# Bulk transfers of a graph kernel: x and a third of the slot clearing on SyncE's queue during the turning of the lists, the other x four tiles a step

## The chip, the cores and the metric

One core of one Trainium2 chip runs the whole kernel. The metric is the device time of one execution in microseconds. The core has five engines (TensorE, here PE; VectorE, DVE; ScalarE, ACT; GpSimd, POOL; SyncE, SP), which run their own instruction streams and meet at semaphores, and 16 DMA engines, which all DMA queues share: SP's, ACT's and POOL's.

## The reference

The inputs are x (12500 x 256), 212500 edges sorted by dst (src, dst) and their weights, and the parameters of two layers. What is computed:

```python
h = layernorm(x) @ W                       # W 256 x 256
# src is the row that receives, dst the row that is read (edge_row=src, edge_col=dst)
agg = segment_sum(h[dst] * edge_weight[:, None], src, 12500)
x = x + agg + bias
xn = layernorm(x)
weights = xn @ wr + br
sel = top-k of weights, 6249 rows
y = (gelu(xn[sel] @ w1 + b1) @ w2 + b2) * weights[sel]
out = x + xn + scatter(y at sel)           # the second layer's reference returns processed + xn
```

The change touches the first layer alone.

## The kernel before, in words

x is held in SBUF as 98 tiles of 128 rows (`base`, 128 KB a tile), and the aggregate is added into it. The edges are cut into runs of 1024, two runs a step, 26 steps a part, four parts (k = 0 to 3), 104 steps in all.

`prepare` (lines 350 to 530) is the first block. SP loads the three lists of edges into the last 32 tiles of `base`, used as scratch (LISTS = 32), then tiles 0 to 3 of x, and after POOL's constants it clears the first rows of the last tile's slots (lines 400 to 405). DVE converts the lists, PE turns them in 64 transposes, ACT copies them to `edges`; then the first two pairs of tiles are normalised and multiplied by W. The block ends when all engines have ended it.

`spread` (from line 533) does the edges. For each run SP loads 128 rows of h from `first` on (`window`, L659) and the edges' places in it, broadcast to all partitions (`rel`, L661), in `load_run`. DVE makes the one-hot `pick` from rel (L713), PE multiplies it with the window (L867), ACT scales each message by its weight into `msg` (L929), and POOL scatters 128 messages at a time by an indirect DMA into `space` in HBM (L1005), 16 of them a step. A message's row is the target tile's slots plus its rank among that tile's messages of the part, which DVE and PE count (L707, L771, L774, L779, L849, L853, with ACT's L910 between them). During the next part, the slots of each target tile are read back and summed by one-hot products.

The slots must hold zeros where no message will come. Each target tile has 640 main slots and shares 28 tiles' worth of spare slots (`EXTRA`) a part; the first 416 (FLOOR) of the main ones are always filled, except in the last tile. So `clear_space` (line 330) writes zeros over slots 416 to 639 of n tiles ("buckets") in one DMA from SBUF (L336), with two rows of 1028 bytes to a piece; the spare slots go with one row a piece. In part 0 ACT issues the clearing of space 0 at the end of each step: ten buckets in steps 0 to 8, the last eight and all the spare slots in step 9; from step 11 on it clears space 1, eight buckets a step. POOL waits at step 10 for all clears of space 0, since only from there on can ranks pass 416, and at step 0 for those of the last tile.

Beside the edges, part 0 also makes h: in each of steps 0 to 23 two pairs of tiles of x are normalised (`node_sums`, `node_shifts`, `node_normal`), turned, multiplied by W and stored to HBM, by SP (`node_store`, L321). The first windows need only the first rows of h. x comes in pieces: tiles 0 to 3 in `prepare`; tiles 4 to 7 and 8 to 15 on SP's queue at the start of `spread`, behind the first two runs (L694); tiles 16 to 39, 40 to 65 and 66 to 97 on ACT's queue, issued at the end of steps 0, 1 and 9 behind that step's clearing (L956, L959). DVE waits for them in `node_parts`. The last 32 tiles can be loaded only when the lists have been read.

The order of the work is written out by hand: each engine runs through `steps`, which unrolls the first and last steps and makes loops (Fori) of steps 2 to 8 and 11 to 22 in part 0; the body's j says which of these it is, q is the step, bt the group of four chunks in it. A queue's DMAs start in the order of issue, an engine that can't issue does nothing else.

Of the kernel before, what the change touches and what calls it, by code (L numbers as in the profile page):

```python
# [5 lines left out]
P = 128  # L6
# [20 lines left out]
MAIN = 5  # L27
# [2 lines left out]
FLOOR = 416  # L30
EARLY = 2
LISTS = 32

PAIRS = ((0, 0), (0, 1), (1, 0))

# [85 lines left out]
def build(nc, x, src, dst, wgt, W, bias, wr, br, w1, b1, w2, b2, out):  # L121
# [39 lines left out]
    with ExitStack() as whole:  # L161
        def sem(name):
            return whole.enter_context(nc.semaphore(name))

        def sb(ctx, name, shape, dt=F32):
            return ctx.enter_context(nc.sbuf_tensor(name, shape, dt))

        kit.sem, kit.sb = sem, sb
        kit.ident = sb(whole, "ident", [P, P])
        kit.lower = sb(whole, "lower", [P, P])  # L170
        kit.before = sb(whole, "before", [P, P], BF16)
        kit.ones = sb(whole, "ones", [P, P])
        kit.ones_b = sb(whole, "ones_bf", [P, P], BF16)
        kit.row = sb(whole, "row", [P, P])
        kit.col = sb(whole, "col", [P, 1])
        kit.eps = sb(whole, "eps", [P, 1])
        kit.b1_sb = sb(whole, "b1_sb", [P, KH])
        kit.b2_sb = sb(whole, "b2_sb", [P, D])
        kit.wr_sb = sb(whole, "wr_sb", [P, D])
        kit.br_sb = sb(whole, "br_sb", [P, 1])  # L180
        kit.wts = sb(whole, "wts", [P, NT])
        kit.consts_ready = sem("consts_ready")
        kit.weights_loaded = sem("weights_loaded")
        kit.held = sem("held")


        kit.kept_row = sb(whole, "kept_row", [P, (SG + 2) * TG], I32)
        with ExitStack() as middle:
            kit.base = sb(middle, "base", [P, NT, D])
            with ExitStack() as edge_ctx:  # L190
                kit.tag_row = sb(edge_ctx, "tag_row", [P, PARTS, P])
                kit.bias_sb = sb(edge_ctx, "bias_sb", [P, D])
                kit.zero = sb(edge_ctx, "zero", [P, 2 * kit.ROWLEN])
                kit.first_row = sb(edge_ctx, "first_row", [P, P])
                kit.first_row_r = sb(edge_ctx, "first_row_r", [P, P], F32R)
                kit.limit = sb(edge_ctx, "limit", [1, PARTS, NT])
                kit.edges = sb(edge_ctx, "edges", [P, Q + 1, STEP_RUNS, NFIELD, CH])
                kit.window_row = sb(edge_ctx, "window_row", [1, Q + 1, STEP_RUNS], I32)
                kit.stats = sb(edge_ctx, "stats0", [P, 2, 6])
                kit.mv = sb(edge_ctx, "mv0", [P, 2, 2, 2])  # L200
                kit.std = sb(edge_ctx, "std0", [P, 2, 2])
                kit.shift = sb(edge_ctx, "shift0", [P, 2, 2])
                held = sb(edge_ctx, "held_rows", [P, 4 * MAIN * kit.ROWLEN])
                kit.rows = held[:].rearrange("p (b e) -> p b e", b=4)
                kit.W_sb = held[:, 0:KD * D].rearrange("p (k d) -> p k d", k=KD)
                kit.hs = held[:, 512:512 + 4 * D].rearrange("p (b t d) -> p b t d", b=2, t=2)
                kit.xn = held[:, 1536:1536 + 2 * D].rearrange("p (t d) -> p t d", t=2)
                kit.xT = held[:, 2048:2048 + KD * 2 * P].rearrange("p (k e) -> p k e", k=KD)
                kit.mv_ready = sem("mv0_ready")
                kit.std_ready = sem("std0_ready")  # L210
                kit.root_inverted = sem("root0_inverted")
                kit.stats_ready = sem("stats0_ready")
                kit.shift_ready = sem("shift0_ready")
                kit.xn_made = sem("xn0_made")
                kit.xT_turned = sem("xT_turned")
                kit.xT_copied = sem("xT_copied")
                kit.h_done = sem("h_done")
                kit.h_copied = sem("h_copied")
                kit.bias_added = sem("bias0_added")
                kit.h_stored = [sem(f"h_stored{i}") for i in range(2)]  # L220
                kit.x_loaded = [sem(f"x_loaded{i}") for i in range(6)]
                kit.last_cleared = sem("last_tile_cleared")
                kit.any_wide = sb(edge_ctx, "any_wide", [1, 1])
                kit.flag = sb(edge_ctx, "flag", [1, 1], I32)
                kit.tail_cleared = [sem(f"tail_cleared{i}") for i in range(2)]
                kit.space_cleared = [sem(f"space_cleared{i}") for i in range(2)]
                prepare(nc, kit)
                spread(nc, kit)
                finish(nc, kit)
            with ExitStack() as after:  # L230
                w1_parts = sb(after, "w1_parts", [P, 2, KD, H], F32R)
                w2_parts = sb(after, "w2_parts", [P, 2, KH, D], F32R)
                kit.w1_parts, kit.w2_parts = w1_parts, w2_parts
                choose(nc, kit)
                ffn(nc, kit)
# [88 lines left out]
def tile_rows(a, g, tiles=TG, step=TG * P):  # L324

    return a[bass.ds(g * step, tiles * P), :].rearrange("(t p) d -> p t d", p=P)
# [13 lines left out]
def prepare(nc, kit):  # L340
# [8 lines left out]
    with ExitStack() as c:  # L349
# [44 lines left out]
        def _(sp):  # L394
            for a, t, loaded in ((dst, dst_i, dst_loaded), (src, src_i, src_loaded), (wgt, wgt_f, wgt_loaded)):
                sp.dma_start(t[0:1, 0, :], a[0:E1].rearrange("(o e) -> o e", o=1)).then_inc(loaded, 16)
                sp.dma_start(t[0:1, 1, :], a[E1 - OVER:2 * E1 - OVER].rearrange("(o e) -> o e", o=1)).then_inc(loaded, 16)
                for q0, q1 in ((1, 8), (8, Q)):
# [2 lines left out]
            sp.dma_start(base[:, 0:2 * EARLY, :], x[0:2 * EARLY * P, :].rearrange("(t p) d -> p t d", p=P)  # L401
                         ).then_inc(kit.x_loaded[0], 16)
            sp.wait_ge(consts_ready, CONSTS)
            clear_space(sp, kit, 0, NT - 1, 1, 0, 2 * P, kit.tail_cleared[0])
            clear_space(sp, kit, 0, NT - 1, 1, 2 * P, FLOOR - 2 * P, kit.tail_cleared[0])

# [112 lines left out]
def spread(nc, kit):  # L519
# [5 lines left out]
    with ExitStack() as c:  # L525
# [121 lines left out]
        def _(sp):  # L647
# [28 lines left out]
            def body(k, j, q):  # L676
# [3 lines left out]
                for bt in range(GROUPS_A_STEP):  # L680
                    for item in items(k, j, q, bt):
                        load_rows(k, *item)
                    if bt == 0 and not (k == 0 and j == 0):
                        load_run(k, q, 1)
                    if bt == 2 and not (j == 25 and k == PARTS - 1):
                        load_run(k if j < 25 else k + 1, q + 1, 0)
                    if k == 0 and bt % 2 == 1 and node_lives(j, q, bt, 2):
                        p, b = node_slot(j, q, bt)
                        node_store(kit, sp, p - 2, b)

            load_run(0, 0, 0)
            load_run(0, 0, 1)
            for i, (t0, t1) in enumerate(((2 * EARLY, 4 * EARLY), (4 * EARLY, 4 * EARLY + 8))):
                sp.dma_start(base[:, t0:t1, :], kit.x[t0 * P:t1 * P, :].rearrange("(t p) d -> p t d", p=P)  # L694
                             ).then_inc(kit.x_loaded[1 + i], 16)
            steps(sp, body)

        @block.vector
        def _(dve):
# [40 lines left out]
            def node_parts(j, q, bt):  # L740
                if bt % 2 == 0:
# [2 lines left out]
                        dve.wait_ge(kit.x_loaded[1], 16)  # L744
                    if j == 1 and bt == 0:
                        dve.wait_ge(kit.x_loaded[2], 16)
                    if j == 9 and bt == 0:
                        dve.wait_ge(kit.x_loaded[4], 16)
                    if node_lives(j, q, bt, 0):
                        node_sums(kit, dve, p, b)  # L750
                else:
# [2 lines left out]
                        node_shifts(kit, dve, p, b)  # L754
                    if j < 24 and node_lives(j, q, bt, 1):
                        add_bias(p - 1)
                    if j == 1 and bt == 3:
                        dve.wait_ge(kit.x_loaded[3], 16)
                    if j == 10 and bt == 3:
                        dve.wait_ge(kit.x_loaded[5], 32)  # L760

            def add_bias(p):
                dve.wait_ge(kit.xn_made, p + 1)
# [140 lines left out]
        def _(act):  # L904
# [28 lines left out]
            def body(k, j, q):  # L933
# [7 lines left out]
                    if k == 0 and j < 24:  # L941
                        node_parts(j, q, bt)
                if k == 0 and j < 9:
                    clear_space(act, kit, 0, 10 * q, 10, FLOOR, MAIN * P - FLOOR)
                if k == 0 and j == 9:
                    clear_space(act, kit, 0, 90, NT - 90, FLOOR, MAIN * P - FLOOR)
                    clear_space(act, kit, 0, kit.extra0[0], EXTRA, MAIN * P, P)
                if k == 0 and j == 11:
                    clear_space(act, kit, 1, (q - 11) * 8, 8, FLOOR, MAIN * P - FLOOR)
                if k == 0 and j == 23:  # L950
                    clear_space(act, kit, 1, 96, 2, FLOOR, MAIN * P - FLOOR)
                    clear_space(act, kit, 1, kit.extra0[1], EXTRA, MAIN * P, P)
                if k == 0 and j in (0, 1, 9):
                    n = {0: 0, 1: 1, 9: 2}[j]
                    t0, t1 = ((16, 40), (40, NT - LISTS), (NT - LISTS, NT - 1))[n]
                    act.dma_start(base[:, t0:t1, :], kit.x[t0 * P:t1 * P, :].rearrange("(t p) d -> p t d", p=P)  # L956
                                  ).then_inc(kit.x_loaded[3 + n], 16)
                    if n == 2:
                        act.dma_start(base[0:kit.LAST, NT - 1, :], kit.x[N - kit.LAST:N, :]).then_inc(kit.x_loaded[5], 16)  # L959
                if k == 0 and j == 24:  # L960
                    clear_space(act, kit, 1, NT - 1, 1, 0, 2 * P, kit.tail_cleared[1])
                    clear_space(act, kit, 1, NT - 1, 1, 2 * P, FLOOR - 2 * P, kit.tail_cleared[1])
# [24 lines left out]
        def _(pool):  # L987
            def body(k, j, q):
                if j == 0 and k < 2:
                    pool.wait_ge(kit.tail_cleared[k], 32)  # L990
                if k == 0 and j == 10:
                    pool.wait_ge(kit.space_cleared[0], 16 * 11)
                if j == 0 and k > 0:
                    pool.wait_ge(kit.space_cleared[k % 2], 16 * {1: 14, 2: 12, 3: 15}[k])
                if j == 0 and k >= 2:
                    pool.wait_ge(agg_done, ITEMS * (k - 1))
                for bt in range(GROUPS_A_STEP):
# [830 lines left out]
```

## Time and profile before

| what | value |
|---|---|
| median of 3 runs | 2960.9 us (2959.52 to 2969.81) |
| the profiled execution | 2965.41 us |
| its span, first to last instruction | 2963.5 us |
| instructions | 50997 |
| moved by DMA | 705.15 MB, 238 GB/s over the span |
| queue 1 (SP) | 384.69 MB |
| queue 0 (POOL's indirect DMAs) | 231.89 MB |
| queue 10 (ACT) | 87.56 MB |

All times in rows are microseconds from the span's start. In a timeline, "SPq" and "ACTq" are issues of DMAs: the duration is that of the issue, not of the transfer. What stands in brackets is how long the engine was idle before the instruction, and what ended it; "issue" means that nothing the profile shows did. Of DMAs the page gives the time from issue to landing. A row of windows gives, for a stretch, each engine's busy time and instructions, TensorE's granted clock, the mean busy share of the 16 DMA engines, and what they moved.

### The profile page before, as it was taken

Reading aid. Unit: us, or ns where it says so; the run is one execution under the profiler, and the core shown is the slowest. Engines: PE = TensorE matmul, PEld = TensorE weight load, DVE = VectorE, ACT = ScalarE, POOL = GpSimd, SP = SyncE. Lnnn points to the kernel's source line nnn. Section 1 sums busy time; section 2 is a strip of 40 time slices with the busy share of each in tenths; the row PEclk is TensorE's granted clock in tenths of the full one; section 3 lists DMA queues with packets and bytes.
Section 4 is the critical chain, followed back from the end, with each engine's and each line's share of the span. In section 5 each row is a group of like instructions: output and inputs, shape, how many; then the busy total and the mean of one; then the engine's idle time right before and its main releaser. Section 6 shows DMA issues by size and latency. Waiting matters only on the chain. (4 is left out here: it accounts for less than half of the span.)

```text
span 2963.5 us, 50997 instructions
## 1 busy us (share of the span) xinstructions
PE 2514.8 (85%) x12659; PEld 2043.0 (69%) x12659; DVE 1893.3 (64%) x4128; ACT 1054.9 (36%) x3300; POOL 1900.0 (64%) x1848
## 2 busy tenths in 40 slices
PE   4677477767899999899999989999997699539997
PEld 3455355555788778688877767888776588429996
DVE  4455366555677666576766656777665599866664
ACT  3455255544333334333333333333333022122221
POOL 1566377677677767777777777777777155542443
PEclk8899799989999999999999999999999899759999
DMA  4988878799999999699999868999996799721222
GB/s 118 290 240 247 217 240 253 236 245 250 282 281 293 279 276 288 214 294 286 277 283 279 265 218 272 294 286 279 278 270 210 246 353 352 279 96 30 42 45 37
DMA packets 313254, 705.15 MB, mean 238 GB/s; under 512 B 45211, under 2 KB 158508, under 8 KB 312858
## 3 DMA queue, kind: packets, MB, share of 16 engines
q1 hardware_dynamic: 159624, 384.69, 45.5%
q0 software_dynamic: 89264, 231.89, 23.1%
q10 hardware_dynamic: 64279, 87.56, 10.3%
q8 instruction: 36, 0.59, 0.1%
q14 instruction: 51, 0.42, 0.0%
HBM read 378.97 MB, written 325.00 MB: 238 GB/s over the span
## 5 line engine op out<-in xcount | busy, mean ns | idle before, releaser
L1005 POOL DMA_INDIRECT space<-msg,put_row x1664 | 1615.2, 971 | 676.7 <-issue 420.4
L867 PE MATMUL msg_ps<-window,pick 128*128 128x256 f32 x3328 | 818.1, 390 | 142.1 <-ACT msg L929 128.9
L867 PEld LDWEIGHTS msg_ps<-window,pick 128*128 128x128 f32 x3328 | 638.0, 194 | 260.3 <-ACT msg L929 137.2
L877 PE MATMUL agg_ps<-held_rows,hot 128*128 128x256 f32 x2940 | 710.8, 388 | 29.1 <-DVE base L735 29.0
L929 ACT ACTIVATE msg<-msg_ps,cur 128x256 f32<-128x256 f32 x1664 | 648.9, 476 | 1.2 <-PE msg_ps L867 1.0
L877 PEld LDWEIGHTS agg_ps<-held_rows,hot 128*128 128x128 f32 x2940 | 538.5, 191 | 99.4 <-DVE base L735 24.2
L910 ACT ACTIVATE before_sum<-rank_ps 128x98 fp32r<-128x98 f32 x416 | 104.5, 251 | 1025.0 <-PE rank_ps L853 985.3
L771 DVE TENSOR_TENSOR found<-rank_ps,home 128x392 f32<-128x392 f32 x416 | 233.7, 562 | 280.8 <-ACT before_sum L910 279.9
L713 DVE TENSOR_TENSOR pick<-rel,known_ps 128x1024 f32<-128x1024 bf16 x208 | 252.7, 1215 | 145.0 <-DMA rel<-rel_rows 140.0
L779 DVE SCALAR_TENSOR_TENSOR put_row<-edges,rank 128x4 int32<-128x4 f32 x416 | 67.8, 163 | 324.0 <-DMA space<-msg,put_row 303.7
L707 DVE TENSOR_TENSOR home<-edges,known_ps 128x392 bf16<-128x392 f32 x416 | 232.0, 558 | 30.5 <-issue 14.2
L725 DVE TENSOR_TENSOR hot<-held_rows,known_ps 128x640 f32<-128x640 f32 x294 | 239.1, 813 | 17.0 <-DMA held_rows<-space 16.2
L849 PE MATMUL rank_ps<-before_sum,first_row_r 128*128 128x490 f32 x416 | 242.4, 583 | 7.3 <-DVE home L707 7.3
L853 PE MATMUL rank_ps<-home,ones_bf 128*128 128x392 bf16 (+3 forms) x1664 | 246.8, 270 | 0.0
L774 DVE TENSOR_REDUCE rank<-found 128x4 f32<-128x392 f32 x416 | 231.6, 557 | 7.1
L853 PEld LDWEIGHTS rank_ps<-home,ones_bf 128*128 128x128 bf16 x1664 | 164.8, 99 | 70.3 <-issue 1.4
L311 PE MATMUL agg_ps<-held_rows 128*128 128x256 f32 x376 | 111.3, 447 | 101.1 <-ACT held_rows L283 101.1
L1153 PE MATMUL last_agg_ps<-held_rows,last_hot 128*128 128x256 f32 x700 | 162.2, 389 | 34.9 <-DVE last_hot L1337 34.8
L1644 POOL DMA_INDIRECT out<-base,to_row x49 | 78.8, 1609 | 162.0 <-DVE base L1707 150.7
L1153 PEld LDWEIGHTS last_agg_ps<-held_rows,last_hot 128*128 128x128 f32 x700 | 134.2, 194 | 61.1 <-DVE last_hot L1337 41.9
L311 PEld LDWEIGHTS agg_ps<-held_rows 128*128 128x128 f32 x376 | 77.8, 218 | 120.8 <-ACT held_rows L283 109.8
L1210 POOL TENSOR_TENSOR junk<-xn,wr_sb 128x1024 f32<-128x1024 f32 (+1 forms) x25 | 57.8, 2312 | 152.8 <-DVE wts L1272 96.8
(199 smaller groups left out, 2519.7 us busy)
## 6 DMA issues: line engine op xcount, KB each, us to landing
held_rows<-space SPq DMA_DIRECT2D x360, 642.5 KB, 6.7
rel<-rel_rows SPq DMA_DIRECT2D x208, 256.0 KB
window<-h_rows SPq DMA_DIRECT2D x208, 128.0 KB
space<-msg,put_row POOLq DMA_INDIRECT x1664
space<-zero ACTq DMA_DIRECT2D x13, 1799.0 KB, 10.9
more_rows<-space SPq DMA_DIRECT2D x32, 642.5 KB, 6.4
space<-zero ACTq DMA_DIRECT2D x9, 2248.8 KB, 13.7
space<-zero ACTq DMA_DIRECT2D x4, 3598.0 KB, 45.0
```

Source lines behind the costliest of these rows:

```text
L707: vec.tensor_tensor(home[:, bt % 2, :, :], own.unsqueeze(2).to_broadcast([P, BATCH, NT]), row_known.unsqueeze(1).to_broadcast([P, BATCH, N ...
L713: vec.tensor_tensor(pick[:, g, :], rel[:, g, :], col_known.to_broadcast([P, RUN_EDGES]), ALU.is_equal).then_inc(pick_ready, 1)
L725: vec.tensor_tensor(hot[:, ring % 2, :, :] if main else extra_hot[:], tags.unsqueeze(2).to_broadcast([P, m, P]), tag_known.unsqueeze(1).to ...
L771: multiplied = st.mark(vec.tensor_tensor(found[:], rank_ps[bt % 2][:, 0:BATCH, :], home[:, bt % 2, :, :], ALU.mult))
L774: summed = st.mark(vec.tensor_reduce(rank[:], found[:], op=ALU.add, axis=AX.X))
L849: t_.matmul(out[:], lhsT=kit.first_row_r[:], rhs=before_sum[:].unsqueeze(1).to_broadcast([P, BATCH + 1, NT]), start=True, stop=False, skip ...
L853: last = t_.matmul(out[:, i + 1:BATCH + 1, :], lhsT=kit.ones_b[:], rhs=own[:, i:i + 1, :].to_broadcast([P, BATCH - i, NT]), start=False, s ...
L867: last = t_.matmul(msg_ps[half][:, i, :], lhsT=pick[:, g, e0:e0 + P], rhs=window[:, g, :], start=True, stop=True)
L877: last = t_.matmul(agg_ps[ring % 2][:, 0, :], lhsT=hot[:, ring % 2, m, :], rhs=data[:, m, 0:D], start=(m == 0), stop=(m == MAIN - 1))
L929: last = act.activation(msg[:, bt, kk, 0:D], msg_ps[half][:, i, :], ACT.Copy, scale=cur[:, g, WGT, k0 + kk:k0 + kk + 1])
L1005: pool.indirect_dma_start(out=space[k % 2], out_offset=bass.IndirectOffsetOnAxis(ap=put_row[:, bt, kk:kk + 1], axis=0), in_=msg[:, bt, kk, ...
L1153: last = t_.matmul(agg_ps[i % RING][:, 0 if n < NT else m, :], lhsT=hot[:, i % RING, m, :], rhs=data[:, m, 0:D], start=(m == 0 or n >= NT) ...
```

## The change

In `prepare` SP issues, behind the constants, tiles 4 to 15 and tiles 16 to 65 of x in two DMAs, then 30 buckets of space 0 in two DMAs of 15, ahead of the clears of the last tile. ACT clears seven buckets in each of steps 0 to 8 (from bucket 30 on), the last five and the spare slots in step 9. Its three loads of x and the one of the last tile are gone. In their place SP issues three tiles (94 to 96) in step 1, four tiles in each of steps 2 to 8 (66 to 93), each after a wait for the one before, and the last tile's rows in step 9, all in group 3 of the step, behind `load_run` of group 2 and ahead of the store of h. DVE's waits and the counts that POOL waits for follow.

```diff
+CLEARED = 30
...
             sp.wait_ge(consts_ready, CONSTS)
+            for i, (t0, t1) in enumerate(((2 * EARLY, 16), (16, NT - LISTS))):
+                sp.dma_start(base[:, t0:t1, :], x[t0 * P:t1 * P, :].rearrange("(t p) d -> p t d", p=P)
+                             ).then_inc(kit.x_loaded[1 + i], 16)
+            for h in range(0, CLEARED, 15):
+                clear_space(sp, kit, 0, h, 15, FLOOR, MAIN * P - FLOOR)
             clear_space(sp, kit, 0, NT - 1, 1, 0, 2 * P, kit.tail_cleared[0])
             clear_space(sp, kit, 0, NT - 1, 1, 2 * P, FLOOR - 2 * P, kit.tail_cleared[0])
...
+                    if k == 0 and j == 1 and bt == 3:
+                        sp.dma_start(base[:, NT - 4:NT - 1, :], tile_rows(kit.x, NT - 4, 3, P)).then_inc(kit.x_step, 16)
+                    if k == 0 and j == 2 and bt == 3:
+                        sp.wait_ge(kit.x_step, 16 * (q - 1))
+                        hold(kit, sp)
+                        sp.dma_start(base[:, bass.ds(4 * q + (NT - LISTS - 8), 4), :],
+                                     tile_rows(kit.x, 4 * q + (NT - LISTS - 8), 4, P)).then_inc(kit.x_step, 16)
+                    if k == 0 and j == 9 and bt == 3:
+                        sp.dma_start(base[0:kit.LAST, NT - 1, :], kit.x[N - kit.LAST:N, :]).then_inc(kit.x_rest, 16)
                     if k == 0 and bt % 2 == 1 and node_lives(j, q, bt, 2):
                         p, b = node_slot(j, q, bt)
                         node_store(kit, sp, p - 2, b)
...
             load_run(0, 0, 0)
             load_run(0, 0, 1)
-            for i, (t0, t1) in enumerate(((2 * EARLY, 4 * EARLY), (4 * EARLY, 4 * EARLY + 8))):
-                sp.dma_start(base[:, t0:t1, :], kit.x[t0 * P:t1 * P, :].rearrange("(t p) d -> p t d", p=P)
-                             ).then_inc(kit.x_loaded[1 + i], 16)
             steps(sp, body)
...
-                    if j == 9 and bt == 0:
-                        dve.wait_ge(kit.x_loaded[4], 16)
...
-                    if j == 1 and bt == 3:
-                        dve.wait_ge(kit.x_loaded[3], 16)
                     if j == 10 and bt == 3:
-                        dve.wait_ge(kit.x_loaded[5], 32)
+                        dve.wait_ge(kit.x_step, 16 * 8)
+                        dve.wait_ge(kit.x_rest, 16)
...
                 if k == 0 and j < 9:
-                    clear_space(act, kit, 0, 10 * q, 10, FLOOR, MAIN * P - FLOOR)
+                    clear_space(act, kit, 0, 7 * q + CLEARED, 7, FLOOR, MAIN * P - FLOOR)
                 if k == 0 and j == 9:
-                    clear_space(act, kit, 0, 90, NT - 90, FLOOR, MAIN * P - FLOOR)
+                    clear_space(act, kit, 0, 63 + CLEARED, NT - 63 - CLEARED, FLOOR, MAIN * P - FLOOR)
                     clear_space(act, kit, 0, kit.extra0[0], EXTRA, MAIN * P, P)
...
-                if k == 0 and j in (0, 1, 9):
-                    n = {0: 0, 1: 1, 9: 2}[j]
-                    t0, t1 = ((16, 40), (40, NT - LISTS), (NT - LISTS, NT - 1))[n]
-                    act.dma_start(base[:, t0:t1, :], kit.x[t0 * P:t1 * P, :].rearrange("(t p) d -> p t d", p=P)
-                                  ).then_inc(kit.x_loaded[3 + n], 16)
-                    if n == 2:
-                        act.dma_start(base[0:kit.LAST, NT - 1, :], kit.x[N - kit.LAST:N, :]).then_inc(kit.x_loaded[5], 16)
...
                 if k == 0 and j == 10:
-                    pool.wait_ge(kit.space_cleared[0], 16 * 11)
+                    pool.wait_ge(kit.space_cleared[0], 16 * 13)
                 if j == 0 and k > 0:
-                    pool.wait_ge(kit.space_cleared[k % 2], 16 * {1: 14, 2: 12, 3: 15}[k])
+                    pool.wait_ge(kit.space_cleared[k % 2], 16 * {1: 14, 2: 14, 3: 15}[k])
```

## Rows read from the trace of the kernel before

**Rows 1.** The page, busy time of each engine over the span.

```profile
PE 2514.8 (85%) x12659; PEld 2043.0 (69%) x12659; DVE 1893.3 (64%) x4128; ACT 1054.9 (36%) x3300; POOL 1900.0 (64%) x1848
```

**Rows 2.** The waits of POOL (64 to 345 us) and DVE (50 to 345 us).

```profile
POOL space L1005 <- ACT msg L929: 139.4, 30, 57.5
...
DVE pick L713 <- DMA rel<-rel_rows: 34.5, 10, 8.0
```

**Rows 3.** The windows: busy time of each engine, granted clock, DMA share, GB/s.

```profile
core 0: us, PE busy (x) PEld busy (x) DVE busy (x) ACT busy (x) POOL busy (x), PEclk, DMA share, GB/s
...
20.00:49.50 29.50, 15.22 (x88) 13.22 (x88) 7.14 (x19) 13.41 (x27) 0.00 (x0) 0.88 0.08 28
64.50:140.00 75.50, 47.31 (x212) 35.39 (x211) 35.94 (x93) 31.37 (x96) 44.67 (x46) 0.87 0.90 269
140.00:308.00 168.00, 121.45 (x564) 92.46 (x563) 91.29 (x224) 84.82 (x255) 109.38 (x114) 0.93 0.80 240
...
345.00:380.00 35.00, 30.13 (x143) 22.86 (x143) 22.97 (x61) 20.80 (x63) 25.76 (x27) 0.93 0.59 181
380.00:619.00 239.00, 180.91 (x884) 137.97 (x882) 144.14 (x354) 132.08 (x398) 172.78 (x179) 0.96 0.82 244
```

**Rows 4.** The timeline at the end of step 9 and the standstill.

```profile
307.16 1.02 ACTq L336 DMA_DIRECT2D space<-zero  x2
...
308.21 15.95 ACTq L956 DMA_DIRECT2D base<-in_x  x1
308.76 0.97 POOL L1005 DMA_INDIRECT space<-msg,put_row  x1 [0.30 <-issue]
...
324.19 18.40 ACTq L959 DMA_DIRECT2D base<-in_x  x1
...
344.61 0.97 POOL L1005 DMA_INDIRECT space<-msg,put_row  x1 [34.88 <-ACT msg L929]
```

**Rows 5.** The timeline of a step with ten buckets cleared.

```profile
140.63 0.36 ACTq L336 DMA_DIRECT2D space<-zero  x1
...
148.08 0.34 SPq L659 DMA_DIRECT2D window<-h_rows  x1
...
156.69 1.22 DVE L713 TENSOR_TENSOR pick<-rel,known_ps 128x1024 f32<-128x1024 bf16 x1 [2.81 <-DMA rel<-rel_rows]
...
162.65 0.96 POOL L1005 DMA_INDIRECT space<-msg,put_row  x1 [2.33 <-ACT msg L929]
```

**Rows 6.** The page's DMA issues: count, KB each, median us to landing.

```profile
space<-zero ACTq DMA_DIRECT2D x13, 1799.0 KB, 10.9
...
space<-zero ACTq DMA_DIRECT2D x9, 2248.8 KB, 13.7
space<-zero ACTq DMA_DIRECT2D x4, 3598.0 KB, 45.0
```

**Rows 7.** The windows of 4 us in the standstill, columns as in rows 3.

```profile
308.00:312.00 4.00, 2.91 (x16) 2.00 (x14) 0.00 (x0) 0.62 (x2) 1.43 (x2) 0.92 0.99 296
312.00:316.00 4.00, 0.00 (x0) 0.00 (x0) 0.00 (x0) 0.00 (x0) 0.00 (x0) 0.94 1.04 334
...
328.00:332.00 4.00, 0.00 (x0) 0.00 (x0) 0.00 (x0) 0.00 (x0) 0.00 (x0) 0.50 1.09 131
...
336.00:340.00 4.00, 0.00 (x0) 0.00 (x0) 0.00 (x0) 0.00 (x0) 0.00 (x0) 0.50 1.08 347
```

**Rows 8.** The timeline, first loads to first scatter: start, duration, engine, work.

```profile
49.69 0.28 ACT L981 ACTIVATE before_sum<-row 128x98 fp32r<-128x98 f32 x1 [2.69 <-PEq L349]
...
51.06 1.36 SPq L661 DMA_DIRECT2D rel<-rel_rows  x1
...
55.66 1.22 DVE L713 TENSOR_TENSOR pick<-rel,known_ps 128x1024 f32<-128x1024 bf16 x1 [0.61 <-DMA rel<-rel_rows]
...
64.49 1.21 POOL L1005 DMA_INDIRECT space<-msg,put_row  x1 [57.48 <-ACT msg L929]
```

**Rows 9.** The two clears issued at 307 us.

```profile
DMA to landing us min/median/max: 10.9/20.4/29.9
```

More of the change, by code:

```diff
@@ L220, in build @@
                 kit.h_stored = [sem(f"h_stored{i}") for i in range(2)]
-                kit.x_loaded = [sem(f"x_loaded{i}") for i in range(6)]
+                kit.x_loaded = [sem(f"x_loaded{i}") for i in range(3)]
+                kit.x_step = sem("x_step")
+                kit.x_rest = sem("x_rest")
                 kit.last_cleared = sem("last_tile_cleared")
```

## The prediction

> **What bounds the kernel now.** I read the page's busy line first [rows 1]: over the span no engine is near full, so the answer must come stage by stage. The change touches only the part before 680 us, and the waits there come next. POOL, which issues the scatters, waited 139.4 us between 64 and 345 us, nearly all of it for ACT's messages, and DVE waited 34.5 us for the transfer of rel [rows 2]. Then the windows [rows 3]. One indirect DMA keeps POOL busy for 0.97 us and the next follows after 0.30 us (the first POOL row of [rows 4]), 1.275 us in all before rounding, so a step of 16 costs POOL 20.4 us and can't be shorter. POOL's busy time over 0.97 us gives the number of scatters in a window, and 1.275 us for each gives what a free POOL would have needed:
>
> 64.5 to 140 us: 46.1 scatters, 58.7 us needed, 16.8 us lost. This is where 24 and 26 tiles of x (3.1 and 3.4 MB) go down ACT's queue beside the first clears.
> 140 to 308 us: 112.8 scatters, 143.8 us needed, 24.2 us lost in seven steps: 3.4 us a step, with ten buckets cleared in each.
> 308 to 345 us: POOL stands still for 34.9 us [rows 4].
> 380 to 619 us: 178.1 scatters, 227.1 us needed, 11.9 us lost in eleven steps: 1.1 us a step, with eight buckets cleared in each.
>
> So this stage is at POOL's pace, less what the DMA engines take away: their share is 0.80 to 0.90 there. Between 20 and 49.5 us it is 0.08 [rows 3]: while the lists are turned nearly nothing is moved. How a step loses its time is seen in [rows 5]: ACT issues ten buckets at 140.6, SP issues the next window at 148.1, into the middle of that burst (13.7 us to landing, [rows 6]), DVE then waits 2.8 us for rel, and POOL 2.3 us for the message. The standstill is in [rows 4]: ACT's two clears are issued in 1.0 us, but the issue of the last x takes 15.95 us and of its last tile 18.40 us. For 34 us ACT does nothing else, and POOL waits for its message until 344.6.
>
> **Part 1, the start: 15.0 MB move ahead of the first step.** Added to SP's queue in the first block are x tiles 4 to 65 (62 x 128 KB = 8.13 MB) and 30 buckets (224.9 KB each, the 2248.8 KB of [rows 6] over ten: 6.91 MB). SP's own time is free: it has nothing else to do before the block ends. But the first window and rel stand behind all this in the same queue, and the two clears of the tail, for which POOL waits, also. What is moved by 20 us is as before. Then come 8.13 MB of reads at 347 GB/s, the rate of the stretch in which only x was read [rows 7]: 23.4 us; 6.91 MB of zeros at about 300 GB/s, by the 296 of 308 to 312 us, where clears were the bulk [rows 7]: 23.0 us; rel's store and two stores of h, 0.95 MB by the code's shapes, at 300: 3.2 us. The queue is empty at 20 + 49.6 = 70 us. The first pick then starts at about 73 (3 us for the first loads, where [rows 8] show 4.6 us from rel's issue to pick). From pick to the first scatter stay 8.8 us [rows 8]: it moves from 64.5 to 82 us, **17.5 us later**. Bounds: all at 347 gives 78; zeros at 131 GB/s, the worst of [rows 7], take 52.7 us and give 111.
>
> A rule on this: the Trainium skill, DMA: Bandwidth & Descriptors, Anatomy of one DMA, fits a transfer as 2 us plus its bytes at 436 GB/s. By it the 16.0 MB would take 37 us, and the first scatter would come 13 us sooner than I say. No stretch of this trace moved over 347 GB/s in these 4 us windows [rows 7], so I keep the rows' rates.
>
> A row on SP: issues of ACT were held 15.95 and 18.40 us behind some thousand pieces [rows 4]. SP's will be held too. As SP needs only be free by about 66 us, this costs nothing if it is held no longer than the queue takes to drain; if SP is let go only at 70, the block ends there, and by the 14.8 us from the first instruction of the next block, at 49.7, to the first scatter [rows 8] that is 3 us more. The Trainium skill, Perfetto Trace Analysis, DMA Instruction — HWDGE, has an issuing instruction last until all its descriptors are made, which speaks for those 3 us; the trace's held issues fit it.
>
> **Part 2, steps 0 to 9.** Removed: two x loads on ACT's queue (behind which SP's loads shared the engines), and three of ten buckets in each of nine steps. Added: one DMA a step on SP's queue, 512 KB, or 384 in step 1, in seven Fori steps and one other. SP issues it behind the load of the next rel and ahead of a store of h: at about 151 us in the step of [rows 5], when the burst of ACT is over. The store of h is then late by the 1.5 us that 512 KB take; its reader comes a step and a half later. The added wait of SP for the previous x piece is for something issued 20 us before: nothing. Bytes per step are 1574 + 512 = 2086 KB, between the 1799 and 2249 KB whose losses are 1.1 and 3.4 us a step. By bytes it would be 2.6. But the loss is made by the overlap of ACT's burst with the load 7.5 us behind it [rows 5], and seven buckets, landing in about 9.6 us by 13.7 x 7/10, leave it 2 us where ten leave 6. That is nearest to the steps of eight buckets, so I take 1.5 us, 13.5 us for the nine; bounds 0 and 3.4 (0 and 31 us). POOL then ends step 9 at 82 + 203.7 (160 scatters) + 13.5 = 299.2 us, where it was 309.7: **10.5 us gained**, so the late start is more than paid back.
>
> **Part 3, the standstill at step 10.** x is gone from ACT's queue, so ACT is no longer held: two clears issue in 1 us as before, with fewer pieces. What is late next is POOL's own wait at step 10 for all clears of space 0, the spare rows (3598 KB) last. They landed 29.9 us after issue [rows 9], at 337.4, only 7 us before ACT's message. POOL finishes step 9 2.3 us after that issue. Three buckets less (0.69 MB at 296) make it 27.6 us, the loads of the steps that now run on beside it give back about 1: POOL stands 26.3 us in place of 34.9, **8.5 us gained**. Bounds: 4.75 MB at 300 GB/s land in 15.8 us (stand 13.5, gain 21.4); the median of the four such clears, most beside running scatters, is 45.0 [rows 6] (stand 42.7, loss 7.8). I take the value by 29.9, since it is the same clear with POOL as still. When POOL goes on, a whole step of messages is ready; the 1.1 us lost at 345 to 380 [rows 3] are gained.
>
> **Part 4, nothing.** Steps 11 to 25, the later parts and the tail are unchanged, and shift as a whole. The two DVE waits for late x are for pieces landed long before; POOL's larger counts wait for the same events. DVE's 8 us for x at step 1 is in the loss above.
>
> Sum: 10.5 + 8.5 + 1 = 20 us off the profiled 2965.4 (its span is 2963.5) gives 2945.4; that execution lies 4.5 us above the median 2960.9, so the forecast is 2941. About 0.5%, 15 us, is what a measurement of this kernel can tell from no change.
>
> **Rivals.**
> A, the forecast, own range a gain of 8 to 32 us: chance 0.50, of which 0.42 over 15 us.
> B, no change: the x piece collides after all, so that steps of 2086 KB lose as much as those of 2249. Then step 9 ends at 82 + 203.7 + 30.6 = 316.3, 6.6 us late, and 9.5 come back at step 10: 2958. A spare-row clear of 45 us gives 2957. For it speak the bytes, against it the order in [rows 5]. Chance 0.19.
> C, more: the spare rows' zeros go at 300 GB/s once no x is queued behind them. 21.4 + 10.5 + 1 = 33 us: 2928. For it: the rate was 334 and fell to 131 later in the stall [rows 7]. Against: no row shows them alone. Chance 0.18.
> D, ACT is still held, as the spare rows fill its queue and not x: no gain at step 10 but 10.5 before it: 2950. Against it is the 1.02 us issue of both clears. Chance 0.05.
> E, slower: the zeros, written in bulk at the start, go at the 131 GB/s of the stall's worst stretch. The first scatter is at 111, step 9 ends at 328.2, 18.5 us late, POOL's stand keeps its length, 1 us is gained: 2978. It decides from about 138 GB/s downwards. For it speaks that this low came while zeros were written; against it that bursts of whole buckets show 296 and 334. Chance 0.08.
>
> **The numbers.** Faster by over 0.5%: 0.42 + 0.18 = 0.60. Slower by over 0.5%: 0.08. Between: 0.32. The range reaches from a little under C, 2924, over A and D to B, 2962, and leaves out E and the ends of the bounds.
>
> **What would show it.** The first scatter at 80 to 85 us (past 95: E); a DMA share near 1 from 20 to 70 us; POOL's loss from there to the end of step 9 near 13 us (near 30: B); no issue on ACTq over 3 us at step 9, and POOL's longest stand there 24 to 29 us, ended by a DMA to space (under 18: C; near 35 behind ACT: D). A long hold of SP beyond 75 us, or a stall of DVE or PE in the first 50 us for want of instructions or lists, would make it wrong in a way that I have no term for.

## The result and the profile after

Over six runs of each, the changed kernel takes 2944.5 us (2936.3 to 2951.3) against 2962.8: a ratio of 0.9938, 95% interval 0.9922 to 0.9955, or 13 to 23 us less. The profiled execution took 2943.0 us with a span of 2941.2, 22.3 us less than before. "Lost" below means as in the prediction: what POOL took for a stretch beyond 1.275 us a scatter.

**The start.** The timeline of the changed kernel, first SP's issues from 6 us on, then the start of the second block (an issue can be grouped: "x4" took 46.95 us together).

```profile
7.06 12.80 SPq L408 DMA_DIRECT2D base<-in_x  x2
19.90 46.95 SPq L339 DMA_DIRECT2D space<-zero  x4
...
67.27 0.29 ACT L985 ACTIVATE before_sum<-row 128x98 fp32r<-128x98 f32 x1 [17.44 <-PEq L352]
68.91 0.76 SPq L669 DMA_DIRECT2D rel<-rel_rows  x1
...
75.68 1.22 DVE L727 TENSOR_TENSOR pick<-rel,known_ps 128x1024 f32<-128x1024 bf16 x1 [3.07 <-DMA rel<-rel_rows]
...
83.43 1.21 POOL L1009 DMA_INDIRECT space<-msg,put_row  x1 [76.40 <-ACT msg L940]
```

SP is held in its issues until 66.85 us; the others reach the end of the block before and wait for it, so the block ends at 67 where it ended at 49.7 [rows 8]. The first scatter comes 19 us later than before. The windows say what was bought with that:

```profile
20.00:43.00 23.00, 12.26 (x78) 11.21 (x79) 7.88 (x20) 12.28 (x25) 0.00 (x0) 0.84 1.10 350
43.00:66.80 23.80, 5.02 (x11) 2.95 (x10) 0.00 (x0) 1.68 (x3) 0.00 (x0) 0.57 0.98 327
83.40:299.70 216.30, 164.42 (x782) 124.83 (x781) 127.11 (x317) 117.00 (x352) 155.66 (x160) 0.94 0.84 243
...
361.00:600.00 239.00, 178.23 (x858) 136.06 (x859) 141.85 (x349) 130.38 (x389) 173.21 (x179) 0.95 0.79 238
```

350 and 327 GB/s flow where 28 did [rows 3]. The 160 scatters of steps 0 to 9 take 216.3 us, where 203.7 is POOL's pace: 12.6 us lost, against 41.5 before. The last row, in steps that the change leaves alone, has the POOL time of its fellow in [rows 3], 173.2 to 172.8.

**A step.** Its timeline shows the order that the prediction spoke of: ACT's burst of seven buckets, rel's load 7.8 us behind it, the x piece behind that.

```profile
141.72 0.34 ACTq L339 DMA_DIRECT2D space<-zero  x1
...
149.55 0.92 SPq L669 DMA_DIRECT2D rel<-rel_rows  x1
150.86 0.40 SPq L700 DMA_DIRECT2D base<-in_x  x1
...
156.31 1.22 DVE L727 TENSOR_TENSOR pick<-rel,known_ps 128x1024 f32<-128x1024 bf16 x1 [1.92 <-DMA rel<-rel_rows]
```

In this step DVE's wait for rel is 1.92 us, where it was 2.81 [rows 5].

**The standstill.** Three views follow: POOL's longest wait from 83 to 330 us (in all, times, longest), the landing of the two clears of step 9, issued at 297.1 and 297.5, and POOL's timeline:

```profile
POOL space L1009 <- DMA space<-zero: 26.1, 1, 26.1
```

```profile
DMA to landing us min/median/max: 6.7/17.1/27.5
```

```profile
298.75 0.97 POOL L1009 DMA_INDIRECT space<-msg,put_row  x1 [0.30 <-issue]
325.84 0.97 POOL L1009 DMA_INDIRECT space<-msg,put_row  x1 [26.12 <-DMA space<-zero]
```

POOL stands 26.1 us, no longer behind ACT, whose two issues take 0.95 us together, but behind the spare slots' zeros. It starts step 10 at 325.8 where it was 344.6 [rows 4].

### The profile page after: what moved, and what is told of

Same layout as the page of the kernel before. It is cut to its first block and busy times, and to the rows that moved or that the text cites. A ratio compares the mean times of both kernels' runs of the same rounds, so it can differ in the third digit from the quotient of the medians.

```text
span 2941.2 us, 51032 instructions
## 1 busy us (share of the span) xinstructions
PE 2512.9 (85%) x12659; PEld 2039.6 (69%) x12659; DVE 1891.9 (64%) x4128; ACT 1058.2 (36%) x3300; POOL 1902.1 (65%) x1848
## 5 line engine op out<-in xcount | busy, mean ns | idle before, releaser
L888 PE MATMUL agg_ps<-held_rows,hot 128*128 128x256 f32 x2940 | 712.6, 389 | 27.4 <-DVE base L749 27.0
L860 PE MATMUL rank_ps<-before_sum,first_row_r 128*128 128x490 f32 x416 | 242.1, 582 | 20.6 <-DVE home L721 20.6
## 6 DMA issues: line engine op xcount, KB each, us to landing
space<-zero ACTq DMA_DIRECT2D x9, 1574.1 KB, 11.2
```

The costliest lines, as they stand in the source:

```text
L860: t_.matmul(out[:], lhsT=kit.first_row_r[:], rhs=before_sum[:].unsqueeze(1).to_broadcast([P, BATCH + 1, NT]), start=True, stop=False, skip ...
L888: last = t_.matmul(agg_ps[ring % 2][:, 0, :], lhsT=hot[:, ring % 2, m, :], rhs=data[:, m, 0:D], start=(m == 0), stop=(m == MAIN - 1))
```

## The experiments

Twelve runs followed, eleven of other kernels and one of the changed kernel again. All numbers but the ratio are from POOL's timeline of the profiled execution: the first scatter, what steps 0 to 9 lost, the stand ahead of step 10, the start of step 10, what steps 11 to 22 lost, and the start of part 1. The ratio is to the kernel before on the same chip; the chips differ between groups of kernels.

| kernel | ratio (95%) | first scatter | lost, 0 to 9 | stand | step 10 | lost, 11 to 22 | part 1 |
|---|---|---|---|---|---|---|---|
| before | 1 | 64.5 | 41.5 | 34.9 | 344.6 | 12.0 | 689.0 |
| changed | 0.9938 (0.9922, 0.9955) | 83.4 | 12.6 | 26.1 | 325.8 | 11.8 | 668.7 |
| changed_again | 0.9940 (0.9921, 0.9959) | 83.4 | 9.6 | 27.0 | 323.7 | 11.1 | 665.6 |
| start_only | 0.9928 (0.9910, 0.9946) | 84.1 | 5.8 | 30.7 | 324.4 | 13.6 | 669.7 |
| x_steps_only | 0.9989 (0.9977, 1.0002) | 63.5 | 43.5 | 28.3 | 339.0 | 19.0 | 688.1 |
| x_ahead_no_clears | 0.9952 (0.9934, 0.9969) | 65.2 | 33.2 | 29.3 | 331.4 | 12.7 | 674.7 |
| spare_in_steps | 0.9923 (0.9905, 0.9942) | 84.4 | 31.0 | 4.5 | 323.7 | 12.8 | 667.3 |
| split_start | 0.9894 (0.9873, 0.9915) | 71.4 | 7.9 | 24.8 | 307.8 | 10.9 | 647.8 |
| smooth_zeros | 0.9919 (0.9898, 0.9939) | 86.0 | 2.7 | 22.6 | 315.0 | 10.1 | 655.5 |
| smooth_both | 0.9846 (0.9828, 0.9865) | 84.0 | 1.2 | 23.5 | 312.4 | 0.1 | 638.8 |
| all_spread | 0.9809 (0.9789, 0.9829) | 71.8 | 19.3 | 1.7 | 296.4 | 0.0 | 625.2 |
| spare_two_rows | 0.9900 (0.9881, 0.9919) | 82.4 | 9.7 | 23.1 | 318.9 | 18.2 | 667.2 |
| smooth_split_two_rows | 0.9791 (0.9772, 0.9811) | 71.5 | 8.9 | 23.3 | 307.4 | 0.0 | 637.5 |
| all_spread_two_rows | 0.9765 (0.9744, 0.9786) | 71.5 | 16.3 | 4.7 | 296.1 | 0.1 | 624.2 |

How far a single profile carries: the two profiles of the changed kernel are 3 us apart in "lost" and 1 in the stand. Steps 11 to 22 say more. Nine kernels clear there in one burst a step, as before, and lost 10.1 to 19.0 us in them. So a few us of "lost" between two profiles prove little.

### Which part of the change gains

**start_only** takes the change's start and leaves the last 32 tiles of x on ACT's queue; the pieces of steps 1 to 9 on SP's are gone.

```diff
                     clear_space(act, kit, 0, kit.extra0[0], EXTRA, MAIN * P, P)
+                    act.dma_start(base[:, NT - LISTS:NT - 1, :], kit.x[(NT - LISTS) * P:(NT - 1) * P, :].rearrange("(t p) d -> p t d", p=P)
+                                  ).then_inc(kit.x_step, 16)
+                    act.dma_start(base[0:kit.LAST, NT - 1, :], kit.x[N - kit.LAST:N, :]).then_inc(kit.x_rest, 16)
...
-                    if k == 0 and j == 1 and bt == 3:
-                        sp.dma_start(base[:, NT - 4:NT - 1, :], tile_rows(kit.x, NT - 4, 3, P)).then_inc(kit.x_step, 16)
...
```

> The changed kernel with its start as it is (x to tile 65 and 30 buckets on SyncE's queue in the first block), but the last 32 tiles of x loaded as before, by ScalarE in step 9. Theory (two independent gains: about 10 us from the work moved into the idle start, about 9 us from x leaving ScalarE's queue in step 9): first scatter at 83 us, step 9 ends on POOL at 297 to 300 us, POOL then stands 31 to 35 us behind ScalarE's message, and ScalarE's issue of x is held over 10 us again; about 10 to 13 us below the kernel before. Rival R1 (the standstill is the whole gain, the start is paid back in full): within 3 us of the kernel before. Rival R2 (the start is the whole gain): equal to the changed kernel within 4 us.

By the ratio it came out as the changed kernel, 21 us below the kernel before where the theory had 10 to 13, so R2 holds. The timeline shows ACT held just as before, 34.4 us, and POOL behind it:

```profile
287.88 14.45 ACTq L950 DMA_DIRECT2D base<-in_x  x1
302.36 19.95 ACTq L952 DMA_DIRECT2D base<-in_x  x1
...
324.35 0.96 POOL L1003 DMA_INDIRECT space<-msg,put_row  x1 [30.74 <-ACT msg L931]
```

Yet step 10 starts at 324.4, between the changed kernel's 325.8 and 323.7. Moving x into the steps shortens the stand by 4.6 us (30.7 to 26.1) and the steps lose 6.8 more (5.8 to 12.6); held against changed_again, both are 3.8. My sum of two gains doesn't hold. The theory was right about the hold of ACT and had the stand to 0.3 us; it missed that the steps lose less without the pieces, so that POOL ended step 9 at 293.6 and not at 297 to 300.

The stand is 4.2 us shorter than in the kernel before, although ACT is held as long. Its hold began 5.7 us before POOL ended step 9 (287.9 and 293.6), where it had been 1.5 us (308.2 and 309.7 [rows 4]).

**x_steps_only** adds the x pieces of steps 1 to 9 alone to the kernel before; ACT's loads of steps 0 and 1 stay.

```diff
+                    if k == 0 and j == 1 and bt == 3:
+                        sp.dma_start(base[:, NT - 4:NT - 1, :], tile_rows(kit.x, NT - 4, 3, P)).then_inc(kit.x_step, 16)
...
-                if k == 0 and j in (0, 1, 9):
+                if k == 0 and j in (0, 1):
```

> The kernel before with one part of the change: the last 32 tiles of x four a step on SyncE's queue, the rest (other x, ten buckets a step) as before. Theory: first scatter at 64.5 us as before; POOL stands 28 to 30 us at step 10 (three more buckets than in the changed kernel) in place of 34.9; steps 2 to 8 now carry 2761 KB of bulk instead of 2249 and lose 1 to 2 us more each; so between 4 us below and 6 us above the kernel before. Rival R1: 15 us or more below it. Rival R3 (an x piece behind the burst is hidden even at ten buckets): 6 to 8 us below it.

The stand is 28.3 us and ends with the zeros' landing, as the theory had it. The steps lose 2.0 us more in all, where the theory had 1 to 2 us in each of seven; that speaks for R3. Step 10 starts 5.6 us earlier, but steps 11 to 22, which are unchanged, lost 19.0 in this profile, and the interval of the ratio takes in no change. By the ratio it is 3 us, within the theory's range and against R1; R3 isn't told apart from the theory by it. So the x pieces cost 2.0 us here and 3.8 or 6.8 by start_only; single pairs of profiles can't tell these apart.

**x_ahead_no_clears** has no buckets in the first block.

```diff
-            for h in range(0, CLEARED, 15):
-                clear_space(sp, kit, 0, h, 15, FLOOR, MAIN * P - FLOOR)
...
-                    clear_space(act, kit, 0, 7 * q + CLEARED, 7, FLOOR, MAIN * P - FLOOR)
+                    clear_space(act, kit, 0, 10 * q, 10, FLOOR, MAIN * P - FLOOR)
```

> The changed kernel without the 30 buckets on SyncE's queue in the first block: x is loaded there, ScalarE clears ten buckets a step again and eight in step 9. Theory: SyncE is let go before 50 us, the first scatter comes at 65 to 68 us, steps 0 to 9 lose 3.5 to 4.5 us each, POOL ends step 9 at 303 to 310 us, and stands 28 to 30 us; 4 to 10 us slower than the changed kernel. Rival R4 (the buckets ahead cost at the start what they save in the steps): equal to the changed kernel within 3 us, as the first scatter comes 17 us sooner.

The first scatter is at 65.2, almost where it was before the change. So x to tile 65 fits under the turning of the lists at a cost of 1.7 us, and against x_steps_only, from which this kernel differs by that alone, step 10 starts 7.6 us earlier (11 us by the ratios). The 30 buckets then cost 18.2 us at the start and give back 20.6 in the steps and 3.2 in the stand: 5.6 net at step 10, which speaks for the theory and not for R4; but by the ratios it is 4 us with overlapping intervals, so the time doesn't decide. Step 9 ended at 302.1, 1 us below the theory's range. In this order the 18.8 us at step 10 are 5.6 for the x pieces, 7.6 for x ahead, 5.6 for the buckets ahead. Taken away last, as in start_only, the pieces are worth nothing: the parts don't add.

### Bytes or bursts

**spare_in_steps** takes the spare slots from step 9 into steps 2 to 8.

```diff
+                if k == 0 and j == 2:
+                    clear_space(act, kit, 0, 4 * q - 8, 4, MAIN * P, P)
...
-                    clear_space(act, kit, 0, kit.extra0[0], EXTRA, MAIN * P, P)
```

> The changed kernel with the spare slots of space 0 cleared four tiles a step in steps 2 to 8 by ScalarE (514 KB each) instead of all 28 at the end of step 9. Theory: what holds POOL at step 10 is the landing of the 3598 KB of spare slots; with five buckets left there it stands under 6 us instead of 26, and the seven steps lose 1 to 2 us more each, so 6 to 15 us below the changed kernel. Rival R5 (the DMA engines bound this stage by bytes, so that a transfer costs the same wherever it stands): equal to the changed kernel within 3 us.

The stand is all but gone (4.5 us), as the theory had it, but the steps lose 18.4 us more where it had 7 to 14, and step 10 starts 2 us earlier. By the ratios it is 4 us, with overlapping intervals. That is R5's result at step 10, and seemed to say that only bytes count. The next four kernels set that theory (TB) against one of bursts (TC).

**split_start**:

```diff
-            for h in range(0, CLEARED, 15):
-                clear_space(sp, kit, 0, h, 15, FLOOR, MAIN * P - FLOOR)
...
             clear_space(sp, kit, 0, NT - 1, 1, 2 * P, FLOOR - 2 * P, kit.tail_cleared[0])
+            clear_space(sp, kit, 0, 0, 15, FLOOR, MAIN * P - FLOOR)
...
             load_run(0, 0, 1)
+            clear_space(sp, kit, 0, 15, 15, FLOOR, MAIN * P - FLOOR)
```

> The changed kernel with the 30 buckets of the start in two halves: 15 in the first block behind the clears of the last tile, the other 15 issued on SyncE's queue at the start of the next block, behind the first two windows and rels. First scatter at 70 to 74 us instead of 83.4 in both theories. Theory TB (from here to step 10 the kernel is bound by bytes through the DMA engines, wherever they stand): steps 0 to 9 lose as much more, POOL starts step 10 within 3 us of the changed kernel. Theory TC (the loss comes from bursts that collide with the loads of window and rel; the engines have room left beside POOL's pace): 6 to 11 us sooner.

POOL's timeline in it, first scatter and start of step 10:

```profile
71.44 1.21 POOL L1009 DMA_INDIRECT space<-msg,put_row  x1 [64.44 <-ACT msg L940]
...
307.79 0.96 POOL L1009 DMA_INDIRECT space<-msg,put_row  x1 [24.79 <-DMA space<-zero]
```

The same bytes, and step 10 starts 18 us earlier, more than TC asked; by the ratios it is 13 us, with intervals that don't meet. 12 of the 18 are the earlier first scatter. The 3.5 MB behind the first loads cost the steps nothing that shows here: they lost 7.9 us.

**smooth_zeros** cuts ACT's clears of steps 0 to 8 in four, **smooth_both** also those of steps 11 to 22 (the j == 11 lines are in it alone):

```diff
-                if k == 0 and j < 9:
-                    clear_space(act, kit, 0, 7 * q + CLEARED, 7, FLOOR, MAIN * P - FLOOR)
+                    if k == 0 and j == 11:
+                        clear_space(act, kit, 1, (q - 11) * 8 + 2 * bt, 2, FLOOR, MAIN * P - FLOOR)
+                    if k == 0 and j < 9:
+                        clear_space(act, kit, 0, 7 * q + CLEARED + 2 * bt, 2 if bt < 3 else 1, FLOOR, MAIN * P - FLOOR)
...
-                if k == 0 and j == 11:
-                    clear_space(act, kit, 1, (q - 11) * 8, 8, FLOOR, MAIN * P - FLOOR)
...
```

> The changed kernel with ScalarE's seven buckets a step (steps 0 to 8) in four DMAs, 2, 2, 2 and 1, one behind each group of four chunks, instead of one at the step's end. The same bytes. Theory TB: step 9 ends on POOL within 3 us of the changed kernel's 299.7. Theory TC: the 12.6 us that steps 0 to 9 lose to POOL's pace fall to 3 to 6, POOL ends step 9 at 290 to 294 us, 6 to 9 us in the time.

> As the kernel with four smaller clears a step, and the clearing of space 1 (eight buckets in steps 11 to 22) in four DMAs of two buckets as well. Theory TC: besides the 6 to 9 us of steps 0 to 9 the 12 us that steps 11 to 22 lose fall to 4 or less, in all 14 to 17 us below the changed kernel. Theory TB: as the changed kernel within 3 us.

TC holds, TB falls: cut in four, the same zeros cost 2.7 and 1.2 us in steps 0 to 9 instead of 12.6, and 0.1 us in steps 11 to 22 instead of 11.8. By the ratios smooth_zeros is 6 us below the changed kernel, with overlapping intervals, and smooth_both 27 us, clear of it. Part 1 starts 30 us earlier in smooth_both than in the changed kernel: 11 and 12 of them are these two, 5 the steps 23 to 25, 3 the stand; TC had asked for half. The windows of smooth_both, over steps 11 to 22 and 0 to 9:

```profile
354.00:593.00 239.00, 189.47 (x948) 144.62 (x946) 150.11 (x366) 141.96 (x422) 181.74 (x189) 0.98 0.84 254
84.00:289.00 205.00, 162.45 (x809) 123.89 (x808) 131.27 (x328) 121.51 (x366) 155.44 (x160) 0.98 0.88 262
```

POOL is busy 181.7 us in 239, which is 0.97 in each 1.275: its own pace. Beside that the DMA engines move 254 and 262 GB/s, more than the 243 of the changed kernel's steps. DVE's waits for rel in steps 11 to 22 (us in all, times, longest), of the changed kernel and of smooth_both:

```profile
DVE pick L727 <- DMA rel<-rel_rows: 15.0, 9, 3.2
...
DVE pick L727 <- DMA rel<-rel_rows: 2.3, 4, 1.0
```

In steps 0 to 9 they fall from 13.9 to 6.4 us. So what was lost in these steps was not room but timing: a burst in front of a load that DVE was waiting for.

**all_spread** joins split_start and smooth_both and puts one tile's spare slots behind each group of steps 2 to 8.

```diff
+                    if k == 0 and j == 2:
+                        clear_space(act, kit, 0, 4 * q - 8 + bt, 1, MAIN * P, P)
...
-                    clear_space(act, kit, 0, kit.extra0[0], EXTRA, MAIN * P, P)
...
```

> All of it together: the start's buckets in two halves, ScalarE's buckets and those of space 1 in four DMAs a step, the spare slots of space 0 one tile behind each group in steps 2 to 8. Theory TC: first scatter at 70 to 74 us, under 10 us lost to step 9, POOL stands under 5 us at step 10: it starts step 10 at 285 to 292 us, where the changed kernel does at 325.8; with space 1 some 35 to 45 us below the changed kernel. Theory TB: as the kernel with the spare slots in the steps (step 10 at 323.7 us) within 4 us.

By the ratios it is 25 us below split_start and 11 below smooth_both, but TC's forecast for the steps missed by far: they lose 19.3 us, though the zeros come in small pieces. TB, which put step 10 at 323.7, missed by 27 us. The 3598 KB of spare slots cost some 20 us wherever they stand: stands of 23 to 27 us, or 18 us in the steps of spare_in_steps, or most of the 19.3 here. That is TB's claim, for these bytes alone; about as many bytes of buckets, cut small, cost next to nothing. Neither theory has both.

**The last four runs**, made together, are changed_again, without an edit, and three that try the size of these pieces. Their common edit:

```diff
-    rows = 2 if count > P else 1
+    rows = 2
```

> The changed kernel once more, so that the kernels of this call can be held against it on the same chip. All theories: 0.992 to 0.996 of the kernel before, first scatter at 83 to 85 us, POOL's stand at step 10 25 to 28 us behind the spare slots' clearing.

> The changed kernel with the spare slots cleared in pieces of two rows (64 pieces of 2056 bytes a tile) in place of one row (128 of 1028); the same bytes. Theory TP (what makes the spare slots dear, at the end of step 9 as in the steps, is the number or size of their pieces): they land 16 to 20 us after issue in place of 27.5, POOL stands 14 to 19 us in place of 26, and with the same clears later in the parts the kernel is 6 to 15 us below the changed one. Theory TQ (it is the bytes, or that the clearing starts from 64 partitions instead of 128 costs as much): the stand stays within 3 us of 26 or grows.

The landing of step 9's clears in spare_two_rows:

```profile
DMA to landing us min/median/max: 7.3/17.3/27.4
```

27.4 us with half the pieces, where it is 27.5 and 29.5 in the two profiles of the changed kernel: TP falls as to the stand (23.1 us, where 14 to 19 were asked; 27.0 in the changed kernel beside it). The time did fall as TP asked, 0.9900 to 0.9940 or 10 us at the median, with intervals that don't meet. The two profiled spans are the same (2936.1 and 2935.8), but that of spare_two_rows was its slowest of five executions, 7 us above the median. The edit also changes the three clears of spare slots in the later parts. By the page of the profile, the median time to landing of all four falls from 43.7 to 34.8 us, so those that go out beside running scatters do land sooner. Whether the 0.4% come from there is not shown.

> Start in two halves, ScalarE's buckets and those of space 1 in four DMAs a step, the spare slots in one DMA at the end of step 9 in pieces of two rows. Theory TC with TP: first scatter at 71 to 73 us, 2 to 8 us lost to step 9, a stand of 12 to 17 us: step 10 starts at 288 to 298 us, and some 2 us around the kernel with all of it spread. With TC alone the stand is 22 to 26 us and step 10 starts at 297 to 306.

> The kernel with all of it spread (spare slots one tile behind each group in steps 2 to 8), its spare slots in pieces of two rows. Theory TP: the 19.3 us that steps 0 to 9 lost in it fall to 6 to 12 us, step 10 starts at 284 to 290 us in place of 296.4, and it is the fastest of all, 6 to 12 us below the one with one-row pieces. Theory TQ: as that kernel within 3 us.

smooth_split_two_rows has TC's first scatter and stand, and step 10 at 307.4, 1.4 us past its range. It joins split_start and smooth_both, but in steps 0 to 9 their gains don't add: 8.9 us are lost, where it is 7.9 in split_start and 1.2 in smooth_both, and step 10 starts where split_start's does (307.8). In these profiles cutting ACT's clears brought nothing before step 10 once half the buckets stood behind the first loads; why is open, and this profile too is that of the slowest of five executions, 8 us above the median. In steps 11 to 22 it brought the same as in smooth_both.

all_spread_two_rows is the fastest, 0.9765, 70 us below the kernel before and 52 below the changed one. TP falls again as to the steps (16.3 us lost, where 6 to 12 were asked) and step 10 (296.1, as all_spread's 296.4). By the ratios it is 13 us below all_spread, with intervals that just don't meet, but the two ran on different chips and the profiled spans don't show it (2891.2 and 2888.9).

## Why the prediction was right, and where it was not

The direction, the forecast of 20 us (20.3 at the start of part 1, 22.3 in the span, 18.4 by the ratio) and POOL's three stations came as told: first scatter 82 and 83.4, end of step 9 299.2 and 299.7, stand 26.3 and 26.1. In part this is luck: changed_again, the same kernel, ended step 9 at 296.7, and under these stations several steps were off.

**The start.** Forecast 17.5 us later, measured 18.9. The engines drained faster than I took, 350 and 327 GB/s for 347 and 300. I had let SP's hold cost nothing if it lasted no longer than the drain, and named 3 us if it did. The hold was the path: the block ended with it, at 67, and 16.2 us followed to the first scatter, where I had 14.8 from [rows 8] for that case; rel took 6.8 us from issue to pick, where it had taken 4.6. Against the path that I summed, the end of the block came 3 us sooner than my empty queue, the pick followed 8.7 us behind it where I had 3, and the first scatter 7.8 us behind the pick where I had 8.8. 3 us too early, 6 too late and 1 too early again nearly cancelled; that is luck too. The rule of the Trainium skill, Perfetto Trace Analysis, DMA Instruction — HWDGE, that an issuing instruction lasts until its descriptors are made, fits the 46.95 us of four issues. The 436 GB/s of the Trainium skill, DMA: Bandwidth & Descriptors, Anatomy of one DMA, belong to a fit for DMAs that GpSimd issues, and by my estimate would have put the first scatter at 69. SP's reached 350 and 327 GB/s in the two windows.

**Steps 0 to 9.** Forecast 13.5 us lost, measured 12.6 and 9.6. The size was right in part by luck, and one of its reasons wrong: I put the x piece behind the burst and gave it no price. start_only puts its price at 6.8 us of the 12.6 by one pair of profiles (3.8 by changed_again, 2.0 by x_steps_only). The seven buckets without it lose 5.8 us in nine steps, 0.6 a step, below the 1.5 that I took for both. Yet they landed later than I had scaled, 11.2 us after issue by the page of the profile and not 9.6, so they overlapped rel's load by 3.4 us (11.2 less 7.8) and not by the 2 us on which I had based my choice.

**The standstill.** The stand was sized to 0.2 us, from the landing of the same clear. But "8.5 us gained" is not what moving x is worth. start_only, with x still on ACT's queue, has 4.2 of the 8.8 measured (34.9 to 30.7), as ACT's hold there begins earlier against POOL; the other 4.6 are about what the steps lose by the pieces. I priced the two parts in different terms of the sum and never asked for the part by itself.

**After it.** The 1 us of step 10 came (1.3 to 0.0), and part 0's other steps are unchanged (12.0 to 11.8).

**The rivals.** B's collision is real, at some third of its price (B has 17 us more loss than the forecast; the x pieces cost 2 to 7). C and E stood on the rate of zeros: in bulk at the start they went at 327 GB/s, which rules E out; step 9's clears landed 27.5 us after issue where C had 15.8, which rules out C. D was wrong: the issue of the clears took 0.95 us.

## What to carry to other kernels

Bulk transfers belong first where the DMA engines idle, and there only as much as fits: x ahead was nearly free, 30 buckets ahead delayed the first step by almost what they gave back, and issuing half of them behind the first loads was worth 18 us at step 10 and 13 in the time. Then cut what is left into pieces that follow the work: the same buckets in four DMAs a step cost next to nothing, in one burst some 1 us a step. Try such gains together too, as those two didn't add before step 10. And when a change has parts, price each part as if it came alone; a sum that comes out right can hide a part that gains nothing on top of the others.

## What I had not expected of the hardware

Queued issues hold their engine for very long: SP 46.95 us for four clears, ACT 19.95 us for 84 rows behind a large load. The 3598 KB of spare slots, behind 1124 KB of buckets, landed 27.4 to 29.5 us after issue at step 10, in 1028-byte as in 2056-byte pieces, while the windows of the start moved 327 GB/s when its 6.9 MB of buckets were written. The DMA engines were not idle meanwhile: from 308 to 312 us of the changed kernel their share is 1.15 and they move 162 GB/s. Why these zeros are so slow the runs don't say.
